# A Mamba-like block on one core: the scan's state left unscaled, u times x made by TensorE with block-diagonal weights, the norm moved to a token layout

## Chip, cores, metric

The kernel runs on one core of a Trainium2 chip. The metric is the device time of one execution in microseconds (us). TensorE does the matmuls, VectorE and GpSimd the elementwise work, ScalarE activations and copies out of PSUM, and SyncE issues the DMAs.

## What is computed

```python
x = jax.random.normal(..., (4, 1024, 512))          # B=4, S=1024, D_MODEL=512; D_INNER=1024, D_STATE=16
xr, gate = jnp.split(x @ W_in.T, 2, axis=-1)
xr = xr + t_emb[:, None, :]
xc = silu(depthwise causal conv of 4 taps over xr + b_conv)
xn = (xc - mu) / jnp.sqrt(var + 1e-05) * ln_g + ln_b
Bm, Cm, dt = jnp.split(xn @ W_xproj.T, 3, axis=-1)
dt = jnp.tanh(dt @ W_dt.T + b_dt) * 0.01
Ad = 1.0 + dt * -jnp.tanh(A_log)
Bd = Bm * jnp.minimum(jnp.linalg.norm(xn, axis=-1, keepdims=True), 1.0)
def step(h, inputs):
    ad, bd, xt, ct = inputs
    h = jnp.clip(h * ad[:, :, None] + bd[:, :, None] * xt[:, None, :], -10.0, 10.0)
    yt = jnp.einsum('bd,bdh->bh', ct, h)
    return (h, yt)
y = ys + D * xn
return x + y * silu(gate) @ W_out.T
```

The scan runs over 1024 positions one after the other. Its state is 4 batches x 16 states x 1024 channels.

## The kernel before

The state lies as 128 partitions x 512: a partition is a batch, a half of the channels and one of the 16 states. The positions are cut into 32 chunks of T = 32 steps. Every engine runs `one(k, kp)` for a chunk k, from k = -2 on, and each such turn holds work of several chunks at once: the scan of chunk k, the second half of the preparation of chunk k+1 (layer norm, projections, gate), the first half of that of chunk k+2 (input product, convolution), and the last part of chunk k-1 (output product, store). The turns in the middle are a hardware loop of two chunks; the order within an engine is written out by hand and each engine takes its instructions strictly in that order. Semaphores tie the engines together.

VectorE does the scan. A step t is L762, `w = xb * par + g(t-1)`, where `xb` is x of this step spread over the partitions in a PSUM bank, and L771, which writes g(t) clipped between two limits. The kernel divides the state by the running product of the decays, so that L762 needs one factor (u over the product), and the limits of L771 are two columns of `par`. Small pieces of other work stand between L762 and L771 at fixed steps: `variance` at steps 3, 4, 6 and `run_prod` at 24 to 31. L762 waits for `x_bc` once in three steps.

TensorE's chunk has eight slots of four steps s. `bring_x` (L326) stands in each step. It needs three bf16 parts of x with 0/1 weights of 96 rows (`sel_s`), and waits until step t-1 has read its bank (`x_used`). With s = 1 stands `contract` (L340), which makes y of four earlier steps. Around them lie input products in quarters (`in_quad`, L305), statistics (L376 to L398), `project` (L409), transposes to tokens (L422), and the output product in eight parts (`out_part`, L362). Two PSUM banks `a_ps` go from one such job to the next, and a job waits for `a_free` of the one but one before it.

GpSimd centres and scales the normed values (L826, L834), convolves (L212 to L221), makes the two lower bf16 parts (L841, L844), gates and adds. ScalarE does the tap products (L554), silu, tanh, roots and copies. SyncE issues, per chunk, x_in, eight transfers `prm` (L268, L269) that turn the projections into the layout of the state, six transfers `xs` of the bf16 parts (L279), the store, and x_res.

## Time and profile before

| | us |
|---|---|
| median of three runs | 1676.91 (1675.12 to 1677.93) |
| the profiled execution, span from first to last instruction | 1673.6 |
| VectorE busy | 1502.3 (90%) |
| TensorE busy (matmuls) | 1480.6 (88%) |
| ScalarE busy | 1092.4 (65%) |
| GpSimd busy | 928.7 (55%) |
| mean granted clock of TensorE | 0.975 of full speed |

The profile gives the profiled execution no time of its own beside its span; the runs' median is 3.3 us longer than the span. Busy shares are means over a start of some 69 us, in which the scan has not begun, 32 chunks, and an end of some 24 us. A step's price is read from the order in time, where two neighbouring rows of one engine give a pitch, and not from the sum of durations, since instructions of an engine overlap a little.

### The profile page before, as it was taken

The numbers are of one execution on the slowest core, as the hardware profiler recorded it, in microseconds if no ns is written. First come the engines' busy times: TensorE is split into PE (matmuls) and PEld (weight loads), VectorE is DVE, ScalarE is ACT, GpSimd is POOL, SyncE is SP. The second block draws the span as 40 slices with busy tenths as digits, with TensorE's granted clock in tenths as the row PEclk, the third lists the DMA queues.
The fourth block names the chain that finished last, engine by engine and source line by source line (L and its number), as shares of the span: only waits on it lengthen the run. The fifth ranks groups of instructions, "written<-read, shape, count | busy, mean of one in ns | idle before, by whom it ended". The sixth has DMA issues, their size and how long they took to land.

```text
span 1673.6 us, 35071 instructions
## 1 busy us (share of the span) xinstructions
PE 1480.6 (88%) x11792; PEld 905.8 (54%) x11792; DVE 1502.3 (90%) x2394; ACT 1092.4 (65%) x2756; POOL 928.7 (55%) x828
## 2 busy tenths in 40 slices
PE   5689999999999999999999999999999999999875
PEld 4555555555555565555555555556555555555331
DVE  2389999999999999999999999999999999999993
ACT  4767666677766667766667776666777666677510
POOL 2355565656565665556565655556655656656411
PEclk8889999999999999999999999999999999999787
DMA  5111101110101111110111011011101011111100
GB/s 188 27 28 28 39 23 39 40 35 25 38 24 35 38 39 29 31 39 20 38 39 39 23 37 31 28 38 39 32 27 39 20 38 39 39 26 29 31 16 19
DMA packets 64665, 60.03 MB, mean 36 GB/s; under 512 B 24576, under 2 KB 51552, under 8 KB 64496
## 3 DMA queue, kind: packets, MB, share of 16 engines
q1 hardware_dynamic: 64624, 59.50, 12.7%
q8 instruction: 24, 0.39, 0.1%
q14 instruction: 17, 0.14, 0.0%
HBM read 23.81 MB, written 8.39 MB: 19 GB/s over the span
## 4 chain that ended last, share of the span: by engine, by line
DVE 79%; issue 13%; PE 2%; ACT 2%; POOL 1%; DVEq 1%; SPq 1%; DMA 0%; POOLq 0%; ACTq 0%
DVE g L771 37%; DVE w L762 37%; DVE par L725 1%; ACT taps L554 1%; DVE rs L701 1%; PE a_ps L305 1%; DVE rs L707 1%; DVE prod L714 0%; DVE tmp L721 0%; DMA mask_s<-mask_d 0%; DVEq L761 0%; PE b_ps L362 0%; POOL y_sum L792 0%; POOL yg L798 0%; PE a_ps L409 0%
## 5 line engine op out<-in xcount | busy, mean ns | idle before, releaser
L762 DVE SCALAR_TENSOR_TENSOR w<-xb,par,g 128x512 f32<-128x512 f32 x1024 | 768.8, 751 | 71.6 <-PE xb L326 11.4
L771 DVE TENSOR_SCALAR g<-w,par 128x512 f32<-128x512 f32 x1024 | 670.5, 655 | 27.2
L305 PEld LDWEIGHTS a_ps<-x_t,w_in_s 128*128 128x128 f32 x4096 | 524.7, 193 | 153.2 <-issue 106.5
L305 PE MATMUL a_ps<-x_t,w_in_s 128*128 128x128 f32 x4096 | 558.8, 280 | 25.3 <-ACTq L628 15.8
L326 PE MATMUL xb<-xs,sel_s 96*128 96x512 bf16 x1024 | 395.6, 387 | 117.5 <-DVE w L762 114.7
L362 PE MATMUL b_ps<-w_out_s,yg 128*128 128x512 f32 x512 | 275.0, 621 | 14.4 <-ACT rstd L596 11.0
L340 PE MATMUL y_ps<-g,cw 128*32 128x512 f32 x2048 | 280.4, 620 | 4.8 <-DVE g L771 4.8
L554 ACT ACTIVATE taps<-a_ps,vec_s 128x128 f32<-128x128 f32 x1024 | 270.8, 415 | 7.8 <-PE a_ps L305 7.8
L326 PEld LDWEIGHTS xb<-xs,sel_s 96*128 96x128 bf16 x1024 | 100.0, 98 | 308.4 <-DVE w L762 279.8
L212 POOL TENSOR_TENSOR cv<-taps 128x512 f32<-128x512 f32 x62 | 69.1, 1115 | 268.4 <-ACT taps L554 268.4
L362 PEld LDWEIGHTS b_ps<-w_out_s,yg 128*128 128x128 f32 x512 | 91.4, 193 | 119.7 <-issue 94.0
L826 POOL TENSOR_TENSOR xn<-xn,mean 128x512 f32<-128x512 f32 x64 | 88.6, 1404 | 94.2 <-ACT st L577 94.2
L601 ACT ACTIVATE xn<-xn,vec_s 128x128 f32<-128x128 f32 x256 | 105.3, 483 | 46.4 <-POOL xn L834 46.4
L792 POOL TENSOR_TENSOR y_sum<-y_sum,d_xn 128x512 f32<-128x512 f32 x64 | 87.6, 1369 | 84.1 <-ACT y_sum L522 84.1
L834 POOL TENSOR_TENSOR xn<-xn,rstd 128x512 f32<-128x512 f32 x64 | 85.7, 1360 | 59.9 <-ACT rstd L596 59.9
L215 POOL TENSOR_TENSOR cv<-cv 128x512 f32<-128x512 f32 x62 | 92.8, 1496 | 4.9
L841 POOL TENSOR_TENSOR x_tok<-x_tok,parts 128x512 f32<-128x512 f32 x64 | 78.7, 1250 | 28.1 <-ACT parts L625 20.8
L798 POOL TENSOR_TENSOR yg<-y_sum,gate 128x512 f32<-128x512 f32 x64 | 87.5, 1367 | 11.8 <-POOL y_sum L792 9.8
L340 PEld LDWEIGHTS y_ps<-g,cw 128*32 128x32 f32 x2048 | 40.7, 109 | 96.6 <-issue 83.8
L851 POOL TENSOR_TENSOR cp<-prm,prod 128x32 f32<-128x32 f32 x32 | 12.8, 401 | 132.8 <-DVE prod L714 132.8
L593 ACT ACTIVATE rs_block<-rs 32x32 f32<-32x32 f32 x128 | 29.1, 227 | 87.9 <-DVE rs L707 86.8
L844 POOL TENSOR_TENSOR parts<-x_tok,parts 128x512 bf16<-128x512 f32 x64 | 80.3, 1275 | 6.0 <-ACT parts L636 6.0
(91 smaller groups left out, 1658.1 us busy)
## 6 DMA issues: line engine op xcount, KB each, us to landing
xs<-parts SPq DMA_DIRECT2D x192, 128.0 KB, 2.4
x_in<-x_d SPq DMA_DIRECT2D x32, 256.0 KB
x_res<-x_d SPq DMA_DIRECT2D x32, 256.0 KB
out_d<-o_sb SPq DMA_DIRECT2D x32, 256.0 KB
w_in_s<-w_in_d SPq DMA_DIRECT2D x4, 512.0 KB, 7.5
w_in_s<-w_in_d SPq DMA_DIRECT2D x1, 2048.0 KB, 11.2
w_out_s<-w_out_d SPq DMA_DIRECT2D x1, 2048.0 KB, 16.1
prm<-pr SPq DMA_DIRECT2D x128, 12.0 KB, 1.8
```

The costliest lines, as they stand in the source:

```text
L215: eng.tensor_tensor(total[:, :], total[:, :], two[:, :], ALU.add).then_inc(step, 1)
L305: mm = pe.matmul(a_ps[job_bank(k, kp, place)][:, TOK * s:TOK * s + TOK], w_in_s[:, c, col0 + chan(jh):col0 + chan(jh) + P], x_t[:, chunk_p ...
L326: pe.matmul(xb[t % XB][:, :], sel_s[:, q, :], xs[kp][:, t % (T // 4), :], start=True, stop=True).then_inc(x_bc, 1)
L340: mm = pe.matmul(y_ps[32 * c:32 * c + 32, :], cw[grp][:, 32 * s:32 * s + 32], g[:, t % RING, :], start=(r == 0), stop=(r == 3), tile_posit ...
L362: mm = pe.matmul(b_ps[:, :], yg[kp][:, B * jh:B * jh + B, :], w_out_s[:, jh, :], start=(jh == 0), stop=(jh == NT - 1))
L554: last = act.activation(taps[quad][:, d, tap, :, HIST:HIST + T], src[:, TOK * d:TOK * d + TOK].rearrange("p (b t) -> p b t", b=B), ACT.Cop ...
L601: last = act.activation(xn[:, jh, :], xn[:, jh, :], ACT.Identity, bias=vec_s[:, jh, V_B:V_B + 1], scale=vec_s[:, jh, V_G:V_G + 1])
L762: dve.scalar_tensor_tensor(out=w[:, :], in0=xb[t % XB][:, :], scalar=par[kp][:, 0, t:t + 1], in1=g[:, (t - 1) % RING, :], op0=ALU.mult, op ...
L771: dve.tensor_scalar(g[:, t % RING, :], w[:, :], par[kp][:, 1, t:t + 1], par[kp][:, 2, t:t + 1], ALU.min, ALU.max).then_inc(clipped, 1)
L792: pool.tensor_tensor(y_sum[grp][:, :, :], y_sum[grp][:, :, :], d_xn[kp][:, :, :].rearrange("p a (b t) -> p (a b) t", t=T)[:, :, sl], ALU.a ...
L798: pool.tensor_tensor(yg[kp][:, :, sl], y_sum[grp][:, :, :], gate[kp][:, :, :].rearrange("p a (b t) -> p (a b) t", t=T)[:, :, sl], ALU.mult ...
L826: pool.tensor_tensor(part, part, mean[:, :].unsqueeze(1).to_broadcast([P, 4, TOK]), ALU.subtract).then_inc(ln_step, 1)
```

## The change

The state is kept as it is. The decay becomes the factor of g in L842 (`par[:, 0]`), the limits in L847 are the constants 10 and -10, and the running product, its reciprocal and `c_times_p` are gone. What L842 adds, u times x, is made by TensorE: `bring_pair` makes two steps at once, one in rows 0 to 63 and one in rows 64 to 127, with x in eight bf16 rows per batch and half (`xs`, part j % 3) and u in block-diagonal bf16 weights `uw`, of which a step takes every sixteenth column. The three parts of u and of x give eight products j. `uw` is zeroed once at the start, and 16 transfers per chunk write the blocks; `xs` takes 16 transfers where it took six. The `prm` transfers are gone. `RING`, the number of states kept, goes from 16 to 8, and L842 waits for `x_bc` once in two steps.

The norm: `raw_stats` takes the unnormed `xc` as weights and makes, per token, the projections, minus the mean, and the mean square. VectorE derives `shift`, `rstd` and the normed projections `bcd` (`variance`, `project`). ScalarE normalizes x in a token layout, GpSimd applies gain and offset (`affine`), ScalarE makes the high part and the sum of squares (`high`), and TensorE transposes back (`to_channels`) for D times x. `select` turns C and dt into the layout of the state and `turn_u` the parts of u. The jobs of TensorE now go through one bank `a_bank` and one bank `b_bank`, and a job waits for the one before it in its bank.

In code, with what lies between left out:

```diff
-RING = 16
-XW = 3
+PAIRS = T // 2
+RING = 8
+JROWS = 8
...
-                    sp.wait_ge(pr_ready, k2)
-                    for b in range(B):
-                        sp.dma_start(prm[32 * b:32 * b + 32, 0:3, :], pr[0:96, T * b:T * b + T]).then_inc(prm_loaded, DMA)
-                        sp.dma_start(prm[32 * b:32 * b + 32, 3, :], pr[96:P, T * b:T * b + T]).then_inc(prm_loaded, DMA)
-                    if has(k, 1, NCH):
-                        sp.wait_ge(x_bc, steps)
-                    for h in range(2):
-                        sp.wait_ge(lo_ready, lo_h[h])
-                        wide = xs[np_][:, :, :].ap[0][0]
-                        for part in range(SPLIT):
-                            rows = bass.AP(tensor=xs[np_][:, :, :].tensor, offset=(2 * part + h) * wide,
-                                           ap=[[XROWS * wide, 4 * B], [512, T // 4], [1, 512]])
-                            sp.dma_start(rows, parts[h][:, part, :]).then_inc(xs_loaded, DMA)
+            def x_rows(np_, h, part):
+                wide = xs[np_][:, :, :].ap[0][0]
+                for j in range(part, JROWS, SPLIT):
+                    rows = bass.AP(tensor=xs[np_][:, :, :].tensor, offset=(JROWS * h + j) * wide,
+                                   ap=[[2 * JROWS * wide, 2 * B], [512, PAIRS], [1, 512]])
+                    sp.dma_start(rows, parts[h][:, part, :]).then_inc(xs_loaded, DMA)
+            def u_blocks(np_):
+                wide = uw[np_][:, :, :].ap[0][0]
+                for r in range(2):
+                    for b in range(B):
+                        for h in range(2):
+                            row, q = 2 * JROWS * (B * r + b) + JROWS * h, PAIRS * (B * r + b)
+                            blocks = bass.AP(tensor=uw[np_][:, :, :].tensor, offset=row * wide + NS * PAIRS * (2 * b + h),
+                                             ap=[[wide, JROWS], [PAIRS, NS], [1, PAIRS]])
+                            sp.dma_start(blocks, u_turned[:, q:q + PAIRS]).then_inc(uw_loaded, DMA)
...
+                    for ready, part in ((hi_ready, 0), (mid_ready, 1)):
+                        for h in range(2):
+                            sp.wait_ge(ready, by_h[h])
+                            x_rows(np_, h, part)
+                    sp.wait_ge(u_out, k2)
+                    u_blocks(np_)
+                    for h in range(2):
+                        sp.wait_ge(lo_ready, by_h[h])
+                        x_rows(np_, h, 2)
...
-            def bring_x(k, kp, t):
-                q = t // (T // 4)
-                if not (at(k, 0) and t < XB):
-                    pe.wait_ge(x_used, k * T + (t - XB + 1))
-                pe.matmul(xb[t % XB][:, :], sel_s[:, q, :], xs[kp][:, t % (T // 4), :],
-                          start=True, stop=True).then_inc(x_bc, 1)
+            def bring_pair(k, kp, p):
+                if not (at(k, 0) and p < 2):
+                    pe.wait_ge(x_used, k * T + (2 * p - 2))
+                for r in range(2):
+                    mm = pe.matmul(xb[(2 * p + r) % XB][:, :], uw[kp][64 * r:64 * r + 64, :, p],
+                                   xs[kp][64 * r:64 * r + 64, p, :], start=True, stop=True)
+                mm.then_inc(x_bc, 1)
...
-                        mm = pe.matmul(a_ps[job_bank(k, kp, STATS)][32 * c:32 * c + 32, TOK * part:TOK * part + TOK],
-                                       mean_w[:, :], src[:, jh, :], start=(jh < 4), stop=(jh >= 4), tile_position=(0, 32 * c))
-                        lhs = w_cols[:, jh, 32 * kind:32 * kind + 32] if kind < 3 else ones_w[:, :]
-                        mm = pe.matmul(a_ps[job_bank(k, kp, PROJ)][32 * kind:32 * kind + 32, 0:TOK], lhs,
-                                       (xn if kind < 3 else sq)[:, jh, :], start=(jh == 0), stop=(jh == NT - 1),
-                                       tile_position=(0, 32 * kind))
-                if part == 1:
-                    mm.then_inc(a_full, 1)
+            def raw_stats(k, part):
...
+                for jh in range(NT):
+                    if part == 0:
+                        mm = pe.matmul(o_ps[:, 0:KIND + 1], xc[:, jh, :], w_all[:, jh, :], start=(jh == 0), stop=(jh == NT - 1))
+                    else:
+                        mm = pe.matmul(o_ps[:, KIND + 1:KIND + 2], sq[:, jh, :], mean_w[:, :], start=(jh == 0), stop=(jh == NT - 1))
+                if part == 1:
+                    mm.then_inc(raw_full, 1)
+            def to_channels(k, h):
+                open_a(k, (A_BK0, A_BK1)[h])
+                pe.wait_ge(x_ready, k * 2 + (3 + h))
+                for j in range(4):
+                    mm = pe.transpose(a_bank[:, P * j:P * j + P], x_tok[h][:, P * j:P * j + P], order_s[:, :])
+                mm.then_inc(a_full, 1)
+            def turn_u(k):
+                open_a(k, A_UT)
+                pe.wait_ge(u_split, k + 2)
+                pe.matmul(a_bank[:, 0:TOK], u_parts[:, :, :].rearrange("p j n -> p (j n)"), ident_b[:, :],
+                          start=True, stop=True).then_inc(a_full, 1)
...
+                        if slot == 0 and front2:
+                            if s < 2:
+                                raw_stats(k, s)
+                            else:
+                                to_tokens(k, s - 2)
...
+                        if slot == 2 and s == 3 and front2:
+                            select(k)
+                        if slot == 3 and s >= 2 and front2:
+                            to_channels(k, s - 2)
+                        if slot == 5 and s == 0 and front2:
+                            turn_u(k)
...
+                            if p == PAIRS and front2:
+                                pe.wait_ge(xs_loaded, (k + 2) * (XS_DMAS * DMA))
+                                pe.wait_ge(uw_loaded, (k + 2) * (UW_DMAS * DMA))
+                                bring_pair(k + 1, np_, 0)
...
+                    high(k, 0)
+                    act.wait_ge(a_full, job_a(k, A_SEL) + 1)
+                    act.activation(th[:, :], a_bank[:, T:2 * T], ACT.Tanh, bias=nvec_s[:, 1:2]).then_inc(th_ready, 1)
...
+                    high(k, 1)
+                    act.wait_ge(sqn_done, k * 2 + 4)
+                    act.activation(norm[:, :], sq_sum[:, 0:1], ACT.Sqrt, bias=sq_sum[:, 1:2]).then_inc(norm_ready, 1)
+                if front1:
+                    tap_products(k, 0, 0, 4)
+                if front2:
+                    for h in range(2):
+                        act.wait_ge(rem_ready, k * 2 + (3 + h))
+                        act.activation(parts[h][:, 1, :], rem[h][:, :], ACT.Copy).then_inc(mid_ready, 1)
+                    times_d(k, np_, 0)
+                if scan:
+                    rows_out(k, 0)
+                if front2:
+                    times_d(k, np_, 1)
+                    act.wait_ge(a_full, job_a(k, A_UT) + 1)
+                    if has(k, 0, NCH):
+                        act.wait_ge(uw_loaded, (k + 1) * (UW_DMAS * DMA))
+                    act.activation(u_turned[:, :], a_bank[:, 0:TOK], ACT.Copy).then_inc(u_out, 1)
+                    act.wait_ge(u_out, k + 2)
+                    act.sem_inc(a_free, 1)
+                if front1:
+                    silu(k + 2, 0, w if at(k, -1) else cv)
...
+            def between(k, place):
+                if place == (2, 0):
+                    variance(k, 0)
+                if place == (2, 1):
+                    variance(k, 1)
+                if place == (3, 0):
+                    project(k, 0)
+                if place == (4, 0):
+                    variance(k, 2)
+                if place == (4, 1):
+                    variance(k, 3)
+                if place == (5, 0):
+                    project(k, 1)
+                if place[0] in (15, 16, 17, 18, 19) and place[1] == 0:
+                    make_u(k, place[0] - 15)
...
-                    dve.scalar_tensor_tensor(out=w[:, :], in0=xb[t % XB][:, :], scalar=par[kp][:, 0, t:t + 1],
-                                             in1=g[:, (t - 1) % RING, :], op0=ALU.mult, op1=ALU.add).then_inc(x_used, 1)
+                    dve.scalar_tensor_tensor(out=w[:, :], in0=g[:, (t - 1) % RING, :], scalar=par[kp][:, 0, t:t + 1],
+                                             in1=xb[t % XB][:, :], op0=ALU.mult, op1=ALU.add).then_inc(x_used, 1)
...
-                    dve.tensor_scalar(g[:, t % RING, :], w[:, :], par[kp][:, 1, t:t + 1], par[kp][:, 2, t:t + 1],
-                                      ALU.min, ALU.max).then_inc(clipped, 1)
+                    dve.tensor_scalar(g[:, t % RING, :], w[:, :], LIM, -LIM, ALU.min, ALU.max).then_inc(clipped, 1)
...
-            def center(k):
-                pool.wait_ge(a_free, job(k, STATS) + 1)
-                for quad in range(2):
-                    part = xn[:, 4 * quad:4 * quad + 4, :]
-                    pool.tensor_tensor(part, part, mean[:, :].unsqueeze(1).to_broadcast([P, 4, TOK]), ALU.subtract).then_inc(ln_step, 1)
-            def scale(k):
-                pool.wait_ge(rstd_out, k + 2)
-                for quad in range(2):
-                    part = xn[:, 4 * quad:4 * quad + 4, :]
-                    pool.wait_ge(ln_step, k * 2 + (3 + quad))
-                    pool.tensor_tensor(part, part, rstd[:, :].unsqueeze(1).to_broadcast([P, 4, TOK]), ALU.mult).then_inc(ln_done, 1)
+            def affine(k, h):
+                pool.wait_ge(xhat_ready, k * 2 + (3 + h))
+                if at(k, -1) and h == 0:
+                    pool.wait_ge(rows_ready, 4)
+                pool.tensor_tensor(x_tok[h][:, :], x_tok[h][:, :], g_row[:, h, :], ALU.mult).then_inc(ln_step, 1)
+                pool.wait_ge(ln_step, k * 2 + (3 + h))
+                pool.tensor_tensor(x_tok[h][:, :], x_tok[h][:, :], b_row[:, h, :], ALU.add).then_inc(x_ready, 1)
...
```

TensorE, slot 3 (steps 14 and 15). Before, the transposes to tokens stand between the x of single steps; `xb` is the bank from which VectorE's step reads, `a_ps` the banks of the jobs:

```order
L297 REGISTER_ALU
L422 MATMUL a_ps<-ident_s,xn 128x128 [waits a_free]
L422 MATMUL a_ps<-ident_s,xn 128x128 x3
L325 REGISTER_ALU
L326 MATMUL xb<-xs,sel_s 128x512 [waits x_used]
```

Now, with the output product `o_ps` there too:

```order
L371 MATMUL o_ps<-w_out_s,yg 128x512
L304 REGISTER_ALU
L422 MATMUL a_bank<-order_s,x_tok 128x128 [waits x_ready,a_free]
L422 MATMUL a_bank<-order_s,x_tok 128x128 x3
L333 REGISTER_ALU
L335 MATMUL xb<-xs,uw 128x512 [waits x_used]
L335 MATMUL xb<-xs,uw 128x512
```

The transposes back now come behind the output part, and the second of them waits for `a_free` of the first, which ScalarE gives behind its products with D; the pair for steps 18 and 19 stands behind it.

SyncE, in the loop, from the first transfer of the parts to the store. Before:

```order
L274 ISA [waits x_bc]
L279 DMA xs<-parts 16x8x512 [waits lo_ready]
L279 DMA xs<-parts 16x8x512 x2
L274 REGISTER_ALU
L279 DMA xs<-parts 16x8x512 [waits lo_ready]
L279 DMA xs<-parts 16x8x512 x2
L283 DMA out_d<-o_sb 4x32x512 [waits out_ready]
```

Now, from the middle parts on:

```order
L248 DMA xs<-parts 8x16x512 [waits mid_ready]
L248 DMA xs<-parts 8x16x512 x2
L259 DMA uw<-u_turned 8x16x16 [waits u_out]
L259 DMA uw<-u_turned 8x16x16 x15
L248 DMA xs<-parts 8x16x512 [waits lo_ready]
L248 DMA xs<-parts 8x16x512
L248 DMA xs<-parts 8x16x512 [waits lo_ready]
L248 DMA xs<-parts 8x16x512
L291 DMA out_d<-o_sb 4x32x512 [waits out_ready]
```

Sixteen issues behind `u_out` and four of the low parts behind them are now the last ahead of the next chunk.

VectorE, the first pieces of a chunk. Before, behind step 3 (`st` is ScalarE's copy of the statistics):

```order
L762 SCALAR_TENSOR_TENSOR w<-xb,par,g 128x512 [waits clipped,x_bc]
L701 TENSOR_TENSOR rs<-st 128x32 [waits a_free]
L771 TENSOR_SCALAR g<-w,par 128x512 [waits x_used]
L762 SCALAR_TENSOR_TENSOR w<-xb,par,g 128x512 [waits clipped]
L704 TENSOR_SCALAR rs<-rs 128x32 [waits var_step]
```

Now, behind step 2 (`raw` is ScalarE's copy of the projections and statistics):

```order
L842 SCALAR_TENSOR_TENSOR w<-g,par,xb 128x512 [waits clipped,x_bc]
L737 TENSOR_SCALAR var<-raw 128x1 [waits raw_out]
L847 TENSOR_SCALAR g<-w 128x512 [waits x_used]
L741 TENSOR_SCALAR var<-var 128x1 [waits var_step]
L842 SCALAR_TENSOR_TENSOR w<-g,par,xb 128x512 [waits clipped]
```

The first piece stands one step earlier and waits for `raw_out`.

## Rows read from the trace of the kernel before

**Rows 1.** Busy time, share and instructions of each engine, from the page
```profile
PE 1480.6 (88%) x11792; PEld 905.8 (54%) x11792; DVE 1502.3 (90%) x2394; ACT 1092.4 (65%) x2756; POOL 928.7 (55%) x828
```

**Rows 2.** The chain of work that ended last, by engine
```profile
DVE 79%; issue 13%; PE 2%; ACT 2%; POOL 1%; DVEq 1%; SPq 1%; DMA 0%; POOLq 0%; ACTq 0%
```

**Rows 3.** Lines 762 and 771: min/median/max in ns, starts; waits in us, times
```profile
L762 DVE SCALAR_TENSOR_TENSOR w<-xb,par,g x1024: 750/751/754, 68.6 to 1648.1; 128x512 f32<-128x512 f32 x171
...
  PE xb L326: 11.4, 5
...
L771 DVE TENSOR_SCALAR g<-w,par x1024: 446/546/1623, 69.4 to 1648.9; 128x512 f32<-128x512 f32 x171
```

**Rows 4.** VectorE in order of time: start us, us, line, operation
```profile
812.14 0.75 DVE L762 SCALAR_TENSOR_TENSOR w<-xb,par,g 128x512 f32<-128x512 f32 x1
...
813.51 0.75 DVE L762 SCALAR_TENSOR_TENSOR w<-xb,par,g 128x512 f32<-128x512 f32 x1
...
817.31 1.54 DVE L771 TENSOR_SCALAR g<-w,par 128x512 f32<-128x512 f32 x1
```

**Rows 5.** Groups of VectorE's instructions by line and shape: busy us, mean ns
```profile
L685 DVE TENSOR_SCALAR taps<-neg_w,vec_s 128x12 f32<-128x12 f32 x32 | 4.4, 236 | 0.0
...
L678 DVE TENSOR_SCALAR neg_w<-vec_s 128x32 f32<-128x32 f32 x1 | 0.2, 181 | 8.1 <-DMA w_in_s<-w_in_d 8.1
```

**Rows 6.** TensorE in order of time, in one chunk
```profile
803.27 0.38 PE L326 MATMUL xb<-xs,sel_s 96*128 96x512 bf16 x1
803.49 1.05 PE L305 MATMUL a_ps<-x_t,w_in_s 128*128 128x128 f32 x8
804.38 0.38 PE L326 MATMUL xb<-xs,sel_s 96*128 96x512 bf16 x1
...
807.35 1.06 PE L340 MATMUL y_ps<-g,cw 128*32 128x512 f32 x8
808.35 1.16 PE L305 MATMUL a_ps<-x_t,w_in_s 128*128 128x128 f32 x8
...
828.98 1.02 PE L362 MATMUL b_ps<-w_out_s,yg 128*128 128x512 f32 x2
829.84 0.38 PE L326 MATMUL xb<-xs,sel_s 96*128 96x512 bf16 x1
```

**Rows 7.** SyncE's DMA issues in order of time, in one chunk
```profile
837.02 0.61 SPq L269 DMA_DIRECT2D prm<-pr  x1
837.68 0.58 SPq L268 DMA_DIRECT2D prm<-pr  x1
...
845.31 3.81 SPq L279 DMA_DIRECT2D xs<-parts  x6
```

**Rows 8.** DMA: packets, MB, share of 16 engines; issues, KB, us to landing
```profile
q1 hardware_dynamic: 64624, 59.50, 12.7%
...
xs<-parts SPq DMA_DIRECT2D x192, 128.0 KB, 2.4
```

**Rows 9.** ScalarE in order of time, in one chunk
```profile
782.00 4.23 ACT L554 ACTIVATE taps<-a_ps,vec_s 128x128 f32<-128x128 f32 x16
...
789.93 2.45 ACT L545 ACTIVATE d_xn<-xn,vec_s 128x128 f32<-128x128 f32 x8
...
793.27 0.63 ACT L636 ACTIVATE parts<-x_tok 128x512 bf16<-128x512 f32 x1 [0.41 <-POOL x_tok L841]
...
795.22 1.28 ACT L639 ACT_TABLE_LOAD   x1
```

**Rows 10.** GpSimd's centring, from the groups: busy us, mean ns
```profile
L826 POOL TENSOR_TENSOR xn<-xn,mean 128x512 f32<-128x512 f32 x64 | 88.6, 1404 | 94.2 <-ACT st L577 94.2
```

**Rows 11.** TensorE in order of time, behind the last scan step
```profile
1649.52 1.93 PE L340 MATMUL y_ps<-g,cw 128*32 128x512 f32 x8 [4.56 <-DVE g L771]
...
1656.66 8.67 PE L362 MATMUL b_ps<-w_out_s,yg 128*128 128x512 f32 x16 [3.37 <-POOL yg L798]
```

**Rows 12.** A stretch at the end: busy us (instructions) by engine, granted clock, DMA
```profile
1656.60:1660.00 3.40, 3.34 (x4) 1.50 (x5) 0.00 (x0) 0.00 (x0) 0.01 (x1) 0.53 0.02 5
```

722 lines of the change are left out of this document (376 added, 346 removed).

## Prediction, made before the run

> **What bounds the kernel now.** I read the busy shares and the chain of waits first [rows 1, 2]: VectorE is busy 90% of the span and holds 79% of the chain. TensorE's 88% makes it the next in line. The two VectorE instructions of a scan step are read next [rows 3]: L762 takes 751 ns every time, L771 takes 546 ns in the median but anything from 446 to 1623. VectorE waited for the scan's matmul only 5 times. The order in time [rows 4] gives the pitch: a plain step goes from 812.14 to 813.51, 1.37 us, and the row at 817.31 is an L771 of 1.54 us beside a busy GpSimd. From the first L762 (68.6) to the last (1648.1) there are 1023 pitches, 1.544 us each, so a chunk of 32 steps lasts 49.4 us: 43.8 of plain steps, and 5.6 of held-up L771s and small pieces. Ahead of the scan lie 68.6 us, behind its last step some 24.
>
> **The change, part by part.** The question is whether VectorE still sets the pace of a chunk, or the chain of work that prepares the next one.
>
> *L771 with constants.* Its two limits become constants, where they were columns of `par`. In the setup a TENSOR_SCALAR with constants on 32 elements took 181 ns, and one with one column on 12 elements 236 ns [rows 5]. The fewer elements took longer, so I put a column at about 60 ns, two at 120. That turns L771's 546 ns into about 425 and the step's 1.37 us into 1.25: 32 x 0.12 = 3.9 us a chunk. Bounds: 0 if the difference has another cause, 3.9 if not. L762 with its inputs swapped keeps one PSUM and one SBUF operand; I leave it at 751 ns. Small pieces go from nine to eleven, narrower ones, mostly in the wait behind L762: nothing to 0.5 us more. VectorE alone would then need 40.0 + 3.6 for held-up L771s + 2.5 for pieces = 46 us.
>
> *The scan's matmuls.* 32 of K=96 become 16 pairs of K=64 in two row halves. One took 0.22 us of the queue ahead of an input matmul (803.27 to 803.49) [rows 6]. A pair costs 0.25 us if the halves overlap, 0.45 if not. I take 0.25: 4 us a chunk, 3 to 4 less than before, all off the path as long as VectorE waits for other things.
>
> *Statistics and projection in one.* The old statistics and projection used 32-column weights in four column strips. The new `raw_stats` has 16 fp32 matmuls with full 128x128 weights, 32 passes. An input group of 8 passes takes 0.89 us (803.49 to 804.38) [rows 6], 0.11 a pass, so 2 x 1.8 us; bounds 1.8 in all (a pass half as long, since few columns stream) and 3.6. I take 3.6, since those rows load such weights. It sits at the start of the chunk with a contraction of 1.0 us (807.35 to 808.35) between.
>
> *DMA issues.* This is the dearest part. SyncE issues six xs transfers in 3.81 us, 0.64 each, and the small prm ones at the same pitch (837.02 to 837.68) [rows 7]. Per chunk it issued 17 and will issue 35. The 16 uw transfers wait for `u_out`, and four xs transfers stand behind them in the queue. TensorE waits for all 20 at slot 7. From `u_out` that is 19 x 0.64 = 12.2 us to the last issue and 2.4 to its landing [rows 8], 14.6 us. Before, six transfers stood at that place: 3.2 + 2.4 = 5.6 us. Packets aren't the limit by the mean: 12.7% of 16 engines' span over 64624 packets is 53 ns each [rows 8], 0.42 us for the 128 packets of a uw transfer, under its 0.64.
>
> The Trainium skill (DMA: Bandwidth & Descriptors, "Issuing engines are not separate DMA queues") says that the time in which a sequencer starts a DMA is usually small relative to the DMA itself. Rows 7 and 8 show 0.64 against 2.4 us for one, but 12.2 against 2.4 for twenty behind each other; by that rule rival A below would hold.
>
> *The chain of a chunk.* Time 0 is the moment at which TensorE, in slot 7 of chunk k, finds xs and uw loaded.
> 1. TensorE: pair 0, two input groups of the gate, pair 1: 2.3. `raw_stats`, contraction, `raw_stats`: 1.8 + 1.0 + 1.8, end 7.1 with 0.2 for the last result. VectorE began chunk k+1 at 0.4, reached its first statistics piece behind step 2 at 3.7, and stands there until ScalarE has copied `raw`, 7.4: **3.7 us of stall, each chunk**, and none of the later steps can pass it.
> 2. The variance goes VectorE, ScalarE (table load 1.28 [rows 9] and square root), VectorE (behind steps 4): `shift` at 11.3.
> 3. Steps 5 to 9 at 1.25 us and 1.0 for held-up L771s: 18.3. TensorE is tied to them by `x_used`, then ends XR0 and `select`: 21.0. In the meantime GpSimd does the gate and four affine operations at 1.4 us [rows 10], done by 17.8, so they hide.
> 4. ScalarE, from `select` on without a gap: tanh and decay 1.0, `high(1)` 1.15, table load and root 1.5, 16 tap products 4.23, two `mid` copies 1.15, four products with D 1.2 (eight took 2.45) [rows 9]: 10.2, so 31.2. Only now is the A bank free for `to_channels(1)`. TensorE has stood at it since about 26, and pair 9 is queued behind, so **VectorE is short of x at step 18 for some 3 us**.
> 5. TensorE: 0.45 for the transposes, slot 4 (four input groups, contraction, two pairs) 5.15, then a pair, an output part of 0.86 [rows 6] and `turn_u`: 1.2. End 38.0.
> 6. ScalarE copies it, 0.3, and SyncE and the transfers take 14.6: 52.9.
>
> After idle times of 4.56 and 3.37 us at the end of the program TensorE's contraction took 1.93 us, not 1.06, and 16 output passes 8.67, not 16 x 0.43 = 6.9 [rows 6, 11]; the granted clock just behind the second gap is 0.53, nearly its lower level of 1.2 GHz [rows 12]. Work behind such a gap loses 0.9 to 1.8 us. The gap of 5 us in item 4 is of that kind. The skill (TensorE: Matmul & The Clock Gate, "HAM oscillation") has the clock at half rate after such idle time. So the period lies between 52.9 and 54.7; I take **54 us against 49.4**.
>
> The sum: 31 periods of 54 = 1674; the last chunk has no preparation beside it, 43; the end 24. The start grows from 68.6 to about 84: 32 small VectorE instructions of 0.24 [rows 5] = 8 us stand ahead of the first convolution, and 18 more issues ahead of the first step, partly hidden; bounds 76 and 92. That is 1825 of span. The span shown is 1673.6 and the median 1676.9, 3.3 lie around it: **1828 us**. In general 154 + 31 x period; it breaks even at a period of 49.1.
>
> **The rivals.**
> *A, the preparation fits and VectorE sets the pace.* Period 46.5, start 80: 1590. For it: preparation overlaps the scan today (5 waits in 1024), TensorE's load goes down, L771 gets shorter. It needs the chain above 6 us shorter than I count, for instance issues of 0.3 us and `raw_stats` of 1.8. Against it: the issue rows are six in a row without a gap. 0.14.
> *B, both meet.* Issue costs as counted, but `raw_stats` at half, no slow clock, no held-up L771 in item 3: period 49 to 51, 1673 to 1735. 0.10, of which a third is faster, a fifth within 0.2%.
> *C, the same chain with every bound at its dear end.* Slow clock at both gaps (items 1 and 4), pairs not overlapping, weights read with a stride of 32 bytes, or packets of 32 bytes that take over 80 ns, from where landing and not issue counts: period 58 to 60, 1952 to 2014. 0.10.
> *D, the constants don't shorten L771.* It moves only items 2 and 3, by 0.12 x 8 = 1 us a chunk, inside my range; in A it would give 1710.
>
> **How the numbers follow.** Forecast (period 51.5 to 57.5, 1751 to 1937) 0.66, A 0.14, B 0.10, C 0.10. Leaving out A and most of C leaves 2 in 10: the range is 1665 to 1940. Faster by over 0.2% (what a measurement of this kernel can tell from no change): 0.14 + 0.03 = 0.17. Within: 0.02. Slower: 0.81.
>
> **What would show it.** The median of the new L771 (425 against 546 ns); an idle time of 3 to 4 us ahead of the first variance piece in each chunk (L737, waiting for ScalarE's raw); TensorE waiting some 5 us at L422 for ScalarE; 16 uw issues at 0.64 us, a wait for a DMA at L335 once a chunk; a chain that runs through SyncE and DMAs where it was 79% VectorE. VectorE's busy share should fall to about 80%. I am wrong if L335 never waits for a DMA: then the prices of items 3 to 5 are too high and A or B holds.

## The result, and the profile after

The changed kernel took 2109.1 us in the median of four runs (2103.7 to 2113.3), the kernel before 1676.6 beside it: 1.258 times as long, 95% interval 1.256 to 1.260. The forecast of 1828 had the right sign and a third of the size; 2109 lies outside its range, which ended at 1940. The profiled execution took 2110.5 us, 2108.3 of it span.

The page of the changed kernel: busy time, granted clock in 40 slices, queue, chain by engine and by line.

```profile
PE 1709.0 (81%) x10208; PEld 1037.7 (49%) x10208; DVE 1396.7 (66%) x2487; ACT 973.3 (46%) x2344; POOL 879.8 (42%) x798
...
PEclk7688889988989988888988888988898988888987
...
q1 hardware_dynamic: 155648, 101.34, 20.4%
...
PE 41%; SPq 18%; ACT 13%; DVE 11%; issue 8%; DMA 7%; POOL 0%; DVEq 0%; ACTq 0%; POOLq 0%
PE b_bank L315 20%; SPq L259 15%; DMA xs<-parts 7%; PE y_ps L350 6%; ACT taps L589 6%; DVE w L842 5%; DVE g L847 5%; PE xb L335 5%; PE o_ps L388 3%; PE o_ps L390 3%; SPq L248 3%; PE o_ps L371 2%; ACT d_xn L605 2%; ACT parts L669 2%; PE a_bank L422 1%
```

VectorE had 79% of the chain [rows 2] and has 11% now; the chain is spread over everything that prepares a chunk. TensorE's mean granted clock fell from 0.975 to 0.866. Its busy time is 228 us above that of [rows 1] with 1584 matmuls fewer.

The scan's two lines (min/median/max in ns, starts) and their waits (us, times), which answer to [rows 3], and the longest waits of TensorE and VectorE (us, times, longest):

```profile
L842 DVE SCALAR_TENSOR_TENSOR w<-g,par,xb x1024: 733/747/751, 103.4 to 2082.7; 128x512 f32<-128x512 f32 x171
...
  PE xb L335: 390.7, 201
```

```profile
L847 DVE TENSOR_SCALAR g<-w x1024: 409/427/1552, 104.2 to 2083.4; 128x512 f32<-128x512 f32 x171
```

```profile
PE a_bank L422 <- ACT d_xn L605: 120.7, 32, 8.5
PE xb L335 <- DMA xs<-parts: 99.9, 32, 6.8
PE a_bank L327 <- ACTq L646: 72.1, 31, 2.8
```

L847 shortened from 546 to 427 ns, as forecast (425), and VectorE waits 391 us for its x, in place of 11. The scan starts at 103.4, and the first step of its last chunk is this row of VectorE's order of time:

```profile
2041.89 0.75 DVE L842 SCALAR_TENSOR_TENSOR w<-g,par,xb 128x512 f32<-128x512 f32 x1 [1.97 <-PE xb L335]
```

31 periods in 1938.5 us are **62.5 us each, against 54 forecast**.

TensorE in order of time, from the moment that the chunk's first pair finds its data (980.58 and 1042.91) to the next:

```profile
980.58 0.44 PE L335 MATMUL xb<-xs,uw 64*128 64x512 bf16 x2 [2.93 <-DMA xs<-parts]
...
1004.21 2.05 PE L315 MATMUL b_bank<-x_t,w_in_s 128*128 128x128 f32 x16
1006.19 0.33 PE L412 MATMUL a_bank<-order_s,bcd 128*32 128x32 f32 x16
...
1016.32 1.12 PE L422 MATMUL a_bank<-order_s,x_tok 128*128 128x128 f32 x4 [3.60 <-ACT d_xn L605]
1017.37 0.65 PE L335 MATMUL xb<-xs,uw 64*128 64x512 bf16 x2
1017.94 1.95 PE L315 MATMUL b_bank<-x_t,w_in_s 128*128 128x128 f32 x8
...
1025.59 0.22 PE L429 MATMUL a_bank<-ident_b,u_parts 128*128 128x128 bf16 x1
...
1042.91 0.44 PE L335 MATMUL xb<-xs,uw 64*128 64x512 bf16 x2 [2.89 <-DMA xs<-parts]
1043.28 3.59 PE L315 MATMUL b_bank<-x_t,w_in_s 128*128 128x128 f32 x16
...
1058.39 1.11 PE L327 MATMUL a_bank<-ident_s,x_in 128*128 128x128 f32 x4 [2.77 <-ACTq L646]
...
1106.19 0.45 PE L335 MATMUL xb<-xs,uw 64*128 64x512 bf16 x2 [2.93 <-DMA xs<-parts]
1106.57 2.05 PE L315 MATMUL b_bank<-x_t,w_in_s 128*128 128x128 f32 x16
```

There are three gaps a chunk: 2.9 us for DMAs at slot 7, 2.8 for ScalarE at x_transpose, 3.6 for ScalarE at the second to_channels. In the rows above each is followed by work near half speed: the 16 matmuls that take 2.05 us at 1004.21 take 3.59 at 1043.28. Windows behind the three gaps, one inside undisturbed work, and one behind the gap at slot 7 of the next chunk (busy us by engine, then the granted clock, DMA share, GB/s):

```profile
1043.20:1046.90 3.70, 3.70 (x20) 3.40 (x18) 2.35 (x4) 0.00 (x0) 0.16 (x1) 0.54 0.23 70
1058.40:1062.00 3.60, 2.92 (x11) 1.65 (x12) 3.29 (x6) 2.13 (x4) 3.52 (x3) 0.50 0.03 7
1016.30:1020.00 3.70, 3.68 (x18) 2.77 (x22) 1.90 (x4) 0.00 (x0) 3.44 (x5) 0.55 0.55 132
1005.00:1012.50 7.50, 7.50 (x52) 3.39 (x50) 6.01 (x13) 5.88 (x19) 1.34 (x1) 1.00 0.23 55
1106.19:1109.79 3.60, 3.60 (x28) 3.03 (x28) 2.82 (x5) 0.60 (x1) 0.40 (x1) 1.00 0.22 61
```

0.50 to 0.55 is the lower level, 1.2 GHz, or near it. Behind the gaps for ScalarE the clock is low in every chunk. Behind the one for DMAs it isn't always: at 1106.19 the gap is as long, and the 16 matmuls take 2.05 us. Of the 29 chunks from 163.57 to 1987.33 nine are like that one and last 62.0 to 62.2 us; the other 20, with a slow clock there, last 62.3 to 64.7. The Trainium skill (TensorE: Matmul & The Clock Gate, "HAM oscillation") tells of this drop behind waits for DMAs. The trace shows it there in most chunks (0.54 at 1043.20), and behind the waits for ScalarE as well (0.50 and 0.55).

SyncE's issues in the same chunk, and VectorE where the next one begins:

```profile
1026.15 10.39 SPq L259 DMA_DIRECT2D uw<-u_turned  x16
1036.59 2.52 SPq L248 DMA_DIRECT2D xs<-parts  x4
```

```profile
1047.30 0.75 DVE L842 SCALAR_TENSOR_TENSOR w<-g,par,xb 128x512 f32<-128x512 f32 x1 [1.37 <-PE xb L335]
1052.38 0.27 DVE L737 TENSOR_SCALAR var<-raw 128x1 f32<-128x1 f32 x1 [4.33 <-ACT raw L631]
...
1056.10 1.21 DVE L747 TENSOR_TENSOR shift<-raw,rstd 128x1 f32<-128x1 f32 x1
```

16 issues, 0.65 us apart, follow `u_out` without a gap, four more at 0.63 follow them; the stall ahead of the first statistics piece is 4.3 us (forecast: 3.7). Of the signs that the prediction named, all are there but one: VectorE's busy share is 66%, not about 80%, as the span grew more than forecast. TensorE's wait at L422 is 3.6 us, where some 5 were named. What the prediction had wrong are sizes, and one judgement on what runs beside what.

### The profile page after: what moved, and what is told of

The parts are those of the page before. It is cut to its first block, busy times and chain, and to the rows that moved or that the text cites. A ratio compares the mean times of both kernels' runs of the same rounds, so it can differ in the third digit from the quotient of the medians.

```text
span 2108.3 us, 32571 instructions
## 1 busy us (share of the span) xinstructions
PE 1709.0 (81%) x10208; PEld 1037.7 (49%) x10208; DVE 1396.7 (66%) x2487; ACT 973.3 (46%) x2344; POOL 879.8 (42%) x798
## 4 chain that ended last, share of the span: by engine, by line
PE 41%; SPq 18%; ACT 13%; DVE 11%; issue 8%; DMA 7%; POOL 0%; DVEq 0%; ACTq 0%; POOLq 0%
PE b_bank L315 20%; SPq L259 15%; DMA xs<-parts 7%; PE y_ps L350 6%; ACT taps L589 6%; DVE w L842 5%; DVE g L847 5%; PE xb L335 5%; PE o_ps L388 3%; PE o_ps L390 3%; SPq L248 3%; PE o_ps L371 2%; ACT d_xn L605 2%; ACT parts L669 2%; PE a_bank L422 1%
## 5 line engine op out<-in xcount | busy, mean ns | idle before, releaser
L842 DVE SCALAR_TENSOR_TENSOR w<-g,par,xb 128x512 f32<-128x512 f32 x1024 | 764.8, 747 | 439.9 <-PE xb L335 390.7
L847 DVE TENSOR_SCALAR g<-w 128x512 f32<-128x512 f32 x1024 | 548.3, 535 | 25.5
L315 PEld LDWEIGHTS b_bank<-x_t,w_in_s 128*128 128x128 f32 x3072 | 457.8, 233 | 175.2 <-issue 168.3
L315 PE MATMUL b_bank<-x_t,w_in_s 128*128 128x128 f32 x3072 | 518.9, 329 | 11.5 <-ACT taps L589 7.8
L335 PE MATMUL xb<-xs,uw 64*128 64x512 bf16 x1024 | 245.8, 476 | 154.1 <-DMA xs<-parts 99.9
L371 PE MATMUL o_ps<-w_out_s,yg 128*128 128x512 f32 x512 | 279.2, 640 | 3.4 <-POOL yg L879 3.4
L589 ACT ACTIVATE taps<-b_bank,vec_s 128x128 f32<-128x128 f32 x1024 | 270.6, 414 | 7.7 <-PE b_bank L315 7.7
L335 PEld LDWEIGHTS xb<-xs,uw 64*128 64x128 bf16 x1024 | 73.7, 140 | 309.1 <-issue 174.7
L211 POOL TENSOR_TENSOR cv<-cv,taps 128x512 f32<-128x512 f32 x124 | 149.3, 1204 | 9.7
L422 PE MATMUL a_bank<-order_s,x_tok 128*128 128x128 f32 x256 | 48.8, 323 | 121.3 <-ACT d_xn L605 120.7
L315 PEld LDWEIGHTS a_bank<-x_t,w_in_s 128*128 128x128 f32 x1024 | 121.4, 191 | 40.7 <-issue 40.7
L315 PE MATMUL a_bank<-x_t,w_in_s 128*128 128x128 f32 x1024 | 139.2, 284 | 0.5 <-ACTq L680 0.5
L422 PEld LDWEIGHTS a_bank<-order_s,x_tok 128*128 128x128 f32 x256 | 34.5, 162 | 162.7 <-ACT d_xn L605 146.0
L737 DVE TENSOR_SCALAR var<-raw 128x1 f32<-128x1 f32 x32 | 8.7, 273 | 145.2 <-ACT raw L631 145.2
```

What stands on the lines that cost most here:

```text
L211: eng.tensor_tensor(rows, rows, tp[:, :, tap, :, tap:tap + T], ALU.add).then_inc(step, 1)
L315: mm = pe.matmul(bank[:, TOK * s:TOK * s + TOK], w_in_s[:, c, col0 + chan(jh):col0 + chan(jh) + P], x_t[:, chunk_par, c, :], start=(c == 0 ...
L335: mm = pe.matmul(xb[(2 * p + r) % XB][:, :], uw[kp][64 * r:64 * r + 64, :, p], xs[kp][64 * r:64 * r + 64, p, :], start=True, stop=True)
L371: mm = pe.matmul(o_ps[:, :], yg[:, B * jh:B * jh + B, :], w_out_s[:, jh, :], start=(jh == 0), stop=(jh == NT - 1))
L422: mm = pe.transpose(a_bank[:, P * j:P * j + P], x_tok[h][:, P * j:P * j + P], order_s[:, :])
L589: last = act.activation(taps[quad][:, d, tap, :, HIST:HIST + T], b_bank[:, TOK * d:TOK * d + TOK].rearrange("p (b t) -> p b t", b=B), ACT. ...
```

## The experiments

The theory (T): the chain of preparation sets the period, with the issues behind `u_out` and the waits of TensorE's queue in it. Rivals: TensorE's added work itself (R1), packets and bytes of uw (R2), VectorE's pace (R3). The kernel before took 1674.6 to 1676.6 beside each group of runs; ratios are against it. "A chunk" below is a period.

### What the issues cost: e1, e2, e5

e1, half of the uw transfers:

```diff
-UW_DMAS = 2 * JROWS
+UW_DMAS = JROWS
-                        for h in range(2):
+                        for h in range(1):
```

> The changed kernel with only 8 of the 16 uw transfers of a chunk (the second half of the channels is left out of the weights, so its state is wrong). Theory T, the chain of the preparation sets the period and the issues behind u_out are one link of it: 8 x 0.65 = 5.2 us less a chunk, 31 x 5.2 = 161 us, 2109 to about 1948. Rival R1, TensorE's own added work (81% busy) sets the period: no change, 2109 within 10. Rival R2, packets and bytes of uw: the same gain as T, but then also in e2.

1949.9 us, ratio 1.164 (1.160 to 1.167): 159 us less, 5.1 a chunk, where T had 161. That the two agree so closely is in part luck: TensorE's wait for DMAs at L335 is all but gone here (1.3 us in all), so another bound was met, as e5 shows below.

e2, all transfers with half their rows:

```diff
-                                             ap=[[wide, JROWS], [PAIRS, NS], [1, PAIRS]])
-                            sp.dma_start(blocks, u_turned[:, q:q + PAIRS])
+                                             ap=[[wide, 4], [PAIRS, NS], [1, PAIRS]])
+                            sp.dma_start(blocks, u_turned[0:4 * NS, q:q + PAIRS])
```

> The changed kernel with all 16 uw transfers, each with half of its rows (4 of 8, 64 packets in place of 128; the products with the other rows are left out). T: the number of issues counts, 0.65 us each as before: the same time, 2109 within 10, with a landing shorter by at most 1 us a chunk (down to 2080). R2, packets: the transfer part halves, as in e1, about 1950.

2067.3, ratio 1.234 (1.229 to 1.238): 42 us less, 13 below the 2080 that T allowed. e1 and e2 move the same number of packets (120832), so packets explain a quarter at most, and R2 falls. Most of that quarter is issue time. The uw issues of e2 and of the changed kernel, in ns:

```profile
L259 SPq DMA_DIRECT2D uw<-u_turned x512: 553/554/591, 84.1 to 1993.8; - x171
```

```profile
L259 SPq DMA_DIRECT2D uw<-u_turned x512: 608/609/636, 85.9 to 2034.5; - x171
```

16 x 0.055 = 0.9 us a chunk, 27 of the 42 us. The landing is not shorter: from the start of the last issue to TensorE's pair are 4.4 to 4.5 us in e2 as in the changed kernel. What does change is the clock behind the gap at slot 7, which is now 2.1 us: it stands at 1.00 behind 26 of 30 such gaps. The other 15 us fit that, but no run isolates them.

e5, the same number of issues, four of them out of the chain:

```diff
                     sp.wait_ge(u_out, k2)
                     u_blocks(np_)
-                    for h in range(2):
-                        sp.wait_ge(lo_ready, by_h[h])
-                        x_rows(np_, h, 2)
```

(the loop stands ahead of the wait for `u_out` instead).

> The changed kernel; SyncE issues the four xs transfers of the low parts ahead of its wait for u_out, not behind the 16 uw transfers. T: the parts are ready some 4 us before u_out, so four issues of 0.63 = 2.5 us go off the chain from u_out to slot 7, 31 x 2.5 = 78 us, and up to twice that where the shorter gap keeps the clock up (e1 cut 5.2 us of issues and gained 5.1 a chunk): 1960 to 2031. R1, TensorE's added work: 2109 within 10. R3, VectorE's pace: no change.

1954.0, ratio 1.166 (1.162 to 1.170): 155 us less for 2.5 us of issues moved, 6 us beyond the far end of what was expected. The profile says why: the wait for DMAs at L335 is gone altogether, and with it the slow clock behind it. The chain of e5:

```profile
PE 63%; ACT 14%; DVE 13%; issue 7%; DMA 1%; SPq 1%; POOL 1%; DVEq 0%; ACTq 0%; POOLq 0%
```

SyncE had 18% and has 1%; TensorE has 63%. e1 and e5 end at the same 1950 to 1954, and neither waits for DMAs any more. I read that as a second bound, just under the first: in this order of work the issues count from 2109 down to there, and below it they don't.

### The columns: e3, e4

e3 is the changed kernel with the columns back, e4 the kernel before with constants:

```diff
-                    dve.tensor_scalar(g[:, t % RING, :], w[:, :], LIM, -LIM, ALU.min, ALU.max)
+                    dve.tensor_scalar(g[:, t % RING, :], w[:, :], lims[:, 0:1], lims[:, 1:2], ALU.min, ALU.max)
```

```diff
-                    dve.tensor_scalar(g[:, t % RING, :], w[:, :], par[kp][:, 1, t:t + 1], par[kp][:, 2, t:t + 1],
+                    dve.tensor_scalar(g[:, t % RING, :], w[:, :], LIM, -LIM,
```

> The changed kernel with L847's two limits as columns of a constant tile again (same values, same result). L847 goes from 427 to 546 ns in the median if a column costs 60 ns. T: VectorE has slack in most of the chunk, and only the steps between its first statistics piece and TensorE's select count, 7 or 8 x 0.12 = 0.9 us a chunk: 2109 to about 2137 (2120 to 2150). Rival R3, VectorE's pace sets the period: 32 x 0.12 = 3.8 us a chunk, +122, 2231.

> The kernel before with one part of the change alone: constants for L771's two limits (they are then not scaled by the state's factor, so the result differs where the limit bites). L771's median falls from 546 to 425 ns. If VectorE sets the pace there: 1024 x 0.12 = 123 us less, 1677 to 1554. If TensorE (88% busy) takes over at once: between 1600 and 1677.

e3: 2142.0, ratio 1.278 (1.259 to 1.297), 33 us more than the changed kernel, where R3 had 122 and T 28. Its two executions lie 27 us apart (2128.6 and 2155.3), so the 33 is loose, but 122 is out. e4: 1624.1, ratio 0.969 (0.965 to 0.973), 52 us less than before, not 123. The line in e3 and in e4:

```profile
L850 DVE TENSOR_SCALAR g<-w,lims x1024: 532/546/1609, 102.1 to 2101.8; 128x512 f32<-128x512 f32 x171
```

```profile
L771 DVE TENSOR_SCALAR g<-w x1024: 361/428/1541, 69.4 to 1595.0; 128x512 f32<-128x512 f32 x171
```

Two columns cost 119 ns in the median in either kernel. In e4 TensorE takes over part of the chain, 40% against VectorE's 39% (it is busy 91%, and VectorE's waits for L326 go up from 5 to 35). This line is the only part of the change that shortens VectorE's row, the old bound: the small pieces come to some 115 us now and 99 before. Alone it gains 3%, but not for free. The old kernel divides its state by the product of the decays, and its limits with it. e4 leaves the scaling of the limits out, so its result is wrong. The constants need the unscaled state, and that needs the new way to make u times x.

### TensorE's queue: e6 to e9

e6 and e9 move the second to_channels, and with it turn_u (the comments give e9's places):

```diff
-                        if slot == 3 and s >= 2 and front2:
-                            to_channels(k, s - 2)
+                        if slot == 3 and s == 2 and front2:
+                            to_channels(k, 0)
+                        if slot == 5 and s == 0 and front2:      # e9: slot == 4 and s == 3
+                            to_channels(k, 1)
-                        if slot == 5 and s == 0 and front2:
+                        if slot == 5 and s == 3 and front2:      # e9: slot == 5 and s == 1
                             turn_u(k)
```

> The changed kernel; the second to_channels moves on TensorE from slot 3 to slot 5, turn_u from the start of slot 5 to its end. T: TensorE no longer stands 3.8 us a chunk at L422 for ScalarE with slot 4 queued behind, nor runs slot 4 (5 us) after ScalarE is done, nor at half clock: u_out comes 6 to 7 us earlier, 61.9 to about 55.5 a chunk, 2109 to 1895 to 1925. Less if TensorE's own row of work becomes the bound, as the vanished DMA wait of e1 hints: then about the 1950 of e1. R1: 2109 within 10. Slower if turn_u, now behind three output parts, comes later than before.

> The changed kernel; the second to_channels moves from slot 3 to the end of slot 4 (not slot 5 as in e6), turn_u from the first to the second step of slot 5. e6 removed the wait at L422 but turn_u stood behind slot 4 and three output parts of TensorE's own work, and gained nothing. T: here to_channels meets a free bank after slot 4, so turn_u comes 3.8 us (the wait) to 5.9 us (wait and half clock behind it) earlier: 61.9 to 56 to 58 a chunk, 1930 to 1990. If what e6 showed is that this wait never was on the chain: 2109 within 15.

Both missed. e6: 2123.0, ratio 1.267 (1.264 to 1.271), 14 us slower. e9: 2070.8, ratio 1.236 (1.232 to 1.239), 38 us faster in place of 120 to 180. The wait at L422 is gone from both, and TensorE runs from select to turn_u with one gap of 1.2 us. Its order of time in e9:

```profile
1019.63 0.65 PE L335 MATMUL xb<-xs,uw 64*128 64x512 bf16 x2 [4.71 <-DMA xs<-parts]
...
1046.31 0.33 PE L412 MATMUL a_bank<-order_s,bcd 128*32 128x32 f32 x16
...
1054.38 1.16 PE L315 MATMUL b_bank<-x_t,w_in_s 128*128 128x128 f32 x8 [1.17 <-ACT taps L591]
...
1063.72 0.22 PE L429 MATMUL a_bank<-ident_b,u_parts 128*128 128x128 bf16 x1
```

From select to turn_u are 17.4 us, of which 1.2 wait: TensorE's own row of work between the two. In the changed kernel they were 19.4 with the wait and the slow clock. So taking the block away uncovers TensorE's row right below it, and putting turn_u one contraction and one output part further back gives 2 us of the gain away again. turn_u starts 44.1 us into the chunk, against 45.0: 0.9 x 31 = 28 of the 38 us. The idle time at slot 7 even grew, 2.9 to 4.7, and the work behind it is slow in every chunk, so that select comes 26.7 us into the chunk in place of 25.6. That takes back half of what the shorter way to turn_u gives.

e7 moves the DMA wait and pair 0 behind slot 7's last input group, e8 the statistics pieces two steps back:

```diff
-                            if p == PAIRS and front2:
-                                pe.wait_ge(xs_loaded, (k + 2) * (XS_DMAS * DMA))
-                                pe.wait_ge(uw_loaded, (k + 2) * (UW_DMAS * DMA))
-                                bring_pair(k + 1, np_, 0)
```

(the same four lines stand behind `in_quad(b_bank, b_full, np_, 1, DI, s)` at s == 3)

> The changed kernel; TensorE's wait for xs and uw with the first pair of the next chunk stands behind the last two input groups of slot 7, not ahead of them. T: 1.9 us of input groups leave the chain, more where the gap and the slow clock behind it (granted clock 0.57, groups of 0.9 us in place of 0.5) shrink: 1.9 to 3.6 us a chunk, 2000 to 2050. R1: no change, as the same work stands in the same queue.

1979.8, ratio 1.182 (1.178 to 1.185): 129 us less, more than the 60 to 110 expected. SyncE and DMAs are still in the chain (20% and 9%), other than in e5, but the gaps are smaller: at slot 7 1.1 us in place of 2.9, with the clock behind it at 1.00 in 28 of 30 chunks, and x_transpose waits in 16 chunks in place of 31.

```diff
-                if place == (2, 0):
+                if place == (4, 0):
                     variance(k, 0)
```

(and (2, 1), (3, 0), (4, 0), (4, 1), (5, 0) to (4, 1), (5, 0), (6, 0), (6, 1), (7, 0))

> The changed kernel; VectorE's six statistics pieces stand two scan steps later (the first behind step 4, not 2; the last behind step 7). T: VectorE does two steps (2.5 us) of what it now does behind the stall of 4.5 us at L737; TensorE's way to select is tied to those steps, so select comes 1.5 to 2.5 us earlier: 2031 to 2062. If the reads of shift by ScalarE and GpSimd and not VectorE's steps hold select, or the pieces come later than they could: no change or up to 40 us slower.

2092.9, ratio 1.249 (1.246 to 1.253): 16 us less, where T had 47 to 78: a miss. VectorE's stall at L737 is gone from e8 (145 us to 9), but its wait for x grew from 391 to 522: a stall of VectorE isn't time that the chain loses. The forecast's 3.7 us of stall were real and nearly free.

### Both bounds together: e10, e11

> e5 and e9 together. In e5 no DMA is waited for and TensorE's own row of work and waits is the chain: 57.5 us a chunk, of which 3.6 wait at L422 and 2.3 half clock behind it. T with TensorE as the next bound: both go, 51.6 a chunk, 1954 - 31 x 5.9 = 1771 (1740 to 1830). If the two edits attack the same idle time: 1930 to 1954.

> e5, e7 and e9 together. In e10 TensorE should no longer find its wait at slot 7 unmet, so the later pair has nothing left to hide: the time of e10 within 20 us. If a DMA wait is left in e10, this one is 30 to 60 us faster; if VectorE, whose first step of a chunk now waits 2 us longer for its pair, is on the chain, it is 30 to 60 us slower.

e10: 1798.8, ratio 1.073 (1.069 to 1.078), inside 1740 to 1830. e5 alone gave 155 and e9 alone 38; together they give 310. In e10 neither the wait for DMAs at L335 nor the one at L422 is left (0.7 and 0.5 us in all); each edit alone had only met the other's bound. e11: 1797.2 (1.072, 1.065 to 1.080): nothing left for the later pair to hide.

### What e10 is made of: e12, e13

e12 takes the second half of raw_stats, 1.95 us of matmuls a chunk, from TensorE:

```diff
-                        mm = pe.matmul(o_ps[:, KIND + 1:KIND + 2], sq[:, jh, :], mean_w[:, :], start=(jh == 0), stop=(jh == NT - 1))
...
+                        act.activation(sq[:, h, :], (a_bank, b_bank)[h][:, :], ACT.Square, scale=DI ** -0.5,
+                                       accum_out=ss[:, h:h + 1]).then_inc(sq_done, 1)
```

> e10 with the second half of raw_stats taken from TensorE: ScalarE squares the two banks of the transposed xc and sums along the row, in place of its two squares in channel layout; VectorE's statistics pieces stand one step later. T with TensorE's row of work as the bound of e10 (52.3 us a chunk, no DMA waited for): 1.95 us of matmuls go, and VectorE's stall of 3.3 us at its first piece, behind which TensorE waits 2.2 for x_used, shrinks by 1 to 2: 48.5 to 50.3 a chunk, 1799 to 1680 to 1740. If the two parts of raw_stats had been hidden: 1799 within 10. If ScalarE's chain to shift grows by the squares it now makes there: slower than e10 by up to 40.

Missed: 1783.5, ratio 1.064 (1.063 to 1.066), 15 us in place of 59 to 119. Its waits name the next bound:

```profile
PE a_bank L328 <- ACTq L650: 116.3, 31, 3.8
```

TensorE is at x_transpose 2 us sooner and finds its bank still held for `shift`; it waits 3.8 us there, and loses more behind it to the slow clock (0.50 to 0.55). e13 changes the order at a chunk's start to shorten that chain, with the same work everywhere:

```diff
+                        if slot == 0 and s == 0 and front2:
+                            to_tokens(k, 0)
+                            to_tokens(k, 1)
+                            raw_stats(k, 0)
...
                     act.activation(std[:, :], var[:, 1:2], ACT.Sqrt, scale=-1.0).then_inc(std_ready, 1)
+                    if back:
+                        rows_out(k - 1, 1)
...
-                if place == (5, 0):
+                if place == (4, 1):
                     variance(k, 2)
-                if place == (5, 1):
                     variance(k, 3)
```

> e12 with the order at a chunk's start changed: TensorE makes the two token transposes ahead of raw_stats, ScalarE squares them meanwhile and makes the root ahead of the row copy, VectorE does the reciprocal and shift in one place behind step 4, y_turn moves to slot 1. The chain from statistics to shift bounds e12 (T): x_tok then comes some 3 us earlier, TensorE's wait of 3.8 us at L328 and the half clock behind it (some 3 us) nearly go: 52.2 to 46 to 48 a chunk, 1784 to 1590 to 1655, below the kernel before (1676). If that wait is only the visible end of another chain (GpSimd's affine, ScalarE's taps): 1730 to 1780.

1677.8, ratio 1.001 (1.000 to 1.002), the time of the kernel before: 106 us less than e12, 3.4 a chunk, short of the 129 to 194 expected. TensorE in e13, at the same place:

```profile
1027.24 1.07 PE L351 MATMUL y_ps<-g,cw 128*32 128x512 f32 x8
1028.24 0.66 PE L336 MATMUL xb<-xs,uw 64*128 64x512 bf16 x4
1029.81 0.65 PE L365 MATMUL o_ps<-perm_s,y_row 128*128 128x128 f32 x4 [0.91 <-ACT y_row L543]
1030.39 1.06 PE L351 MATMUL y_ps<-g,cw 128*32 128x512 f32 x8
1031.94 0.65 PE L328 MATMUL a_bank<-ident_s,x_in 128*128 128x128 f32 x4 [0.48 <-ACTq L652]
```

The wait at x_transpose is 0.5, and the work behind it runs at full speed (granted clock 0.98 from 1000 to 1100).

### What is left: e14 to e17

> e13 with the first pair of the next chunk and its DMA wait behind the last input groups, as in e7. Where TensorE's row is the bound, nothing: e13 within 15 us. Where VectorE is the bound, it waits 2 us longer for its first step: e13 plus 30 to 60. Where the shorter chunk of e13 has brought the DMA wait back: 20 to 60 faster than e13.

> e13 with the two limits as columns of a constant tile again, as in e3 (33 us slower there). If VectorE is now the bound of a chunk: 32 x 0.12 = 3.8 us a chunk, e13 plus 90 to 122. If TensorE's row of work bounds it: e13 plus 20 to 40, as in e3.

e14: 1724.7 (1.029, 1.027 to 1.031), 47 us slower: VectorE's wait for x grew from 108 to 163 us. The edit that gained 129 us in e7 costs 47 here. e15: 1727.3 (1.030, 1.028 to 1.032), 50 us slower, between the two expectations: VectorE's pace counts for 1.6 of the 3.8 us a chunk. I take the bound of e13 to be TensorE in some stretches and VectorE in others; no run separates the stretches.

e16 moves three things more in e13: y_turn behind slot 1's contraction, ScalarE's token banks ahead of turned_out, GpSimd's affine pair ahead of turn_gate. e17 swaps slots 4 and 5 in it.

```diff
                 if front2:
                     affine(k, 0)
                     affine(k, 1)
+                if has(k, 1, NCH):
+                    turn_gate(k - 1, np_, 1)
```

```diff
-                        if slot in (3, 5) and back:
-                            out_part(k - 1, 4 * (slot == 5) + s)
-                        if slot == 4 and front1:
+                        if slot in (3, 4) and back:
+                            out_part(k - 1, 4 * (slot == 4) + s)
+                        if slot == 5 and front1:
```

> e13 with three more moves: y_turn of the chunk before stands behind slot 1's contraction, ScalarE normalises the token banks ahead of its turned_out, GpSimd does the affine pair ahead of turn_gate. TensorE as the bound (T): its waits of 0.91 (row copy), 0.48 (A bank) and 1.15 (taps, since ScalarE gets x_ready earlier) a chunk go, 47.8 to 45.5 to 46.8: 1678 to 1605 to 1645. If VectorE's pace (44.5 without its waits, e15 suggests it is near) takes over: 1640 to 1660. If turn_gate, now behind the affine pair, makes output part 0 late at slot 3: 1680 to 1720.

> e16 with the output parts of slot 5 in slot 4 and slot 4's input groups in slot 5, so that TensorE meets the B bank 4 us later. If a taps wait is left in e16 it goes (1.15 us a chunk, up to 35 us faster); if not, the same time within 10; ScalarE's second taps start at most 1 us later, which could cost up to 20 us through the wait for its silu.

**e16: 1645.7, ratio 0.982 (0.980 to 0.984), 1.8% faster than the kernel before**, though a hair above what T had and inside what VectorE's pace had (1640 to 1660); the run doesn't tell these apart. The A-bank wait fell from 18 to 5 us, the taps wait, which was to go, stayed at 53. e17: 1649.1 (0.985, 0.983 to 0.987): there it goes, 53 to 5, and gains nothing, since a wait for DMAs is back. The waits of e16 and of e17:

```profile
PE b_bank L316 <- ACT taps L586: 53.1, 33, 6.4
PE y_ps L351 <- ACT y_row L543: 25.3, 30, 0.9
...
PE a_bank L328 <- ACTq L652: 4.7, 2, 3.1
```

```profile
PE xb L336 <- DMA uw<-u_turned: 28.9, 27, 4.7
```

And the slices of e16's granted clock, with a window in its middle:

```profile
PEclk8588999999999999999999999999999999999987
```

```profile
1000.00:1100.00 100.00, 92.91 (x640) 55.86 (x632) 88.84 (x156) 63.40 (x162) 58.15 (x52) 1.00 0.29 59
```

TensorE is busy 93% of that stretch and VectorE 89%. All of this is with the 16 uw transfers and the block weights still in place. Between the changed kernel and e16 lie 463 us; one edit on the way moves work to another engine, the sum of squares, and gave 15 us where it was tried (e12). What it is worth in e16 was not run. The rest is order of work: in the main the change was slow by its order, not by its work.

## Why the prediction was right, and where it was wrong

**What failed, in one sentence:** the sum allowed 1.1 us a chunk (up to 1.8) for slow clock, as if one gap a chunk caused it, and the trace shows three gaps, and 3.5 us in every chunk, some 5 in 20 of 29; the terms of items 2, 5 and 6 were too short as well, by 1 to 2 us each.

**The bound, the sign and the mechanism held.** The pace passed from VectorE to the preparation of the next chunk; L847, the stall at L737, the wait at L422, the issues of 0.65 and the DMA wait at L335 came as told. D is out (e3, e4), A needed a chain 6 us shorter, and it turned out 9 longer (62.3 against 52.9).

**The sum.** 154 + 31 x 54 became 172 + 31 x 62.5: 264 of the 282 us missed are the period, and the rest is about what the start is longer (103.4, forecast 84, bounds 76 to 92). There VectorE stands 20.9 us at its first L842, with the first of the same twenty issues at 85.9: I had called them partly hidden, and VectorE waits for all of them. For the chunk from 980.58 (items 3 to 6) and the next one (1, 2), the items against those forecast (in item 3 the steps 5 to 9 add up to 18.55, not to 18.3; it changes nothing else):

| item | ends at, forecast | measured | the item alone, longer by |
| --- | --- | --- | --- |
| 1 raw copied | 7.4 | 9.4 | 2.0 |
| 2 shift | 11.3 | 14.4 | 1.1 |
| 3 select | 21.0 | 25.9 | 1.8 |
| 4 ScalarE's products | 31.2 | 35.7 | -0.4 |
| 5 turn_u | 38.0 | 45.2 | 2.7 |
| 6 uw and xs loaded | 52.9 | 62.3 | 2.2 |

**Item 1, and the allowance for the clock at the end.** The step that failed most is "work behind such a gap loses 0.9 to 1.8 us", put behind the one gap of item 4. There are three, since each wait (for DMAs, for the bank held for shift, at L422) is itself a gap in TensorE's work. The 16 input matmuls behind the first took 3.59 and not 2.05 in this chunk, some 1 us too much in the mean of all chunks; the work behind x_transpose in item 3 and the start of slot 4 in item 5 ran near half speed in every chunk, some 2 and 1.5 us more. e5 and e7 show it from the other side: they took 2.9 and 1.8 us of gap at slot 7 away and gained 5.0 and 4.2 us a chunk, though they shorten the chain in other ways too. For e13 the two are about the same (3.2 and 3.4).

**Item 2**: the one-column `shift` took 1.21 us and the L847 ahead of it 0.97, held up beside GpSimd; I had allowed for that in item 3 only.

**Item 5**: 1.5 of the 2.7 are the slow clock. Most of the rest are terms too short at full clock: four input groups took 4.1 us where I had 3.6, each of three pairs 0.37 for 0.25, the output part 0.96 for 0.86. What was wrong besides, in the expectations of e6 and e9, is my reading of the block: 3.8 us of waiting at L422 looked like 3.8 us of chain. TensorE's own row between select and turn_u runs beside ScalarE's 9.8 us, and it is 16.2 us long in e9, of which 2.1 are the contraction and output part that turn_u was put behind. So removing the block was worth 38 us in all as long as the issues bound the chunk, and 5 us a chunk once they didn't (e5 to e10).

**Item 6**: issues as counted (12.9 for twenty); from the start of the last issue to TensorE's pair are 4.4 us, where I took 2.4 from [rows 8]. Half of uw's packets leaves it at 4.4 (e2), so it isn't they; what makes it longer stays open.

**Pairs**: 0.37 us of the queue each, in the range of 0.25 to 0.45, 2 us a chunk of TensorE's row above what I took. `raw_stats` took 1.9 us of the queue for each half, where I had 1.8 (1047.19 to 1049.13 and 1050.12 to 1052.00).

**Rival C** was the nearest (58 to 60), with 0.10; its "every bound at the dear end" was still 2.5 us a chunk short, with the slow clock at two gaps and not at three, and the start at 84.

**The rule on issuing.** The Trainium skill (DMA: Bandwidth & Descriptors, "Issuing engines are not separate DMA queues") calls a sequencer's time usually small beside the DMA. Here twenty issues take 12.9 us and the landing behind them 4.4. Eight issues fewer gave 159 us (e1), the same packets saved without fewer issues 42 (e2). For small transfers behind each other in this chain the rule doesn't hold.

## What to carry to other kernels

When work is taken from the engine that bounds a pipeline and put into the chain that feeds it, lay out that chain with every engine's whole queue beside it, and price each gap of some 3 us that it tears into TensorE's row twice: once for the gap, once for the work at half clock behind it. Read a wait's worth from what comes next below it: one edit may give 38 us alone and 155 beside another (e9, e5, e10), or 129 us in one order of work and minus 47 in the next (e7, e14). And test the cheap part of a bundle alone: the constants gave 3% in the kernel before (e4, with a wrong result), more than the whole bundle in the best order tried (1.8%, e16). A part that can't be used by itself is still worth timing, as it bounds what the bundle can bring if the rest costs something.

## What the runs showed of the hardware that I had not expected

- A TENSOR_SCALAR on 128x512 takes 546 ns in the median with two columns and 427 or 428 with two constants, in both kernels and both ways (e3, e4).
- An issue of a DMA on SyncE takes 609 ns with 128 pieces of 32 bytes and 554 with 64, so it is mostly a fixed cost.
- Behind TensorE's idle times of 2.75 to 2.78 us (x_transpose) and 3.6 (second to_channels) the granted clock is low in every chunk (0.50 to 0.78). Behind those of 2.9 at slot 7 it is low in 19 cases of 30 (0.50 to 0.72) and 1.00 in eleven, and behind those of 2.1 in e2 it is 1.00 in 26 of 30. With the waits of 0.8 to 1.5 us of e16 it stays at 1.00 from 1000 to 1100.
- The one-column `shift` takes 1.21 us in the median where GpSimd multiplies by the gate beside it (L879, 1.32 us), and 0.16 each time in e13, where GpSimd is idle at its place.
- TensorE's weight load for a pair takes 140 ns (64 rows, elements 32 bytes apart), where the old one took 97 (96 rows, contiguous). Which of the two differences does it wasn't tried.
